# Two attentions whose value products move into the middle of the next unit, and a rotation whose keys' sum is shared between two engines

**Trace summary.** The page is one execution under the profiler, slowest core; times in us unless marked ns, Lnnn a source line. Parts: engine busy times, 40 slices in busy tenths (PEclk is TensorE's granted clock), DMA queues, the critical chain, the costliest instruction groups (busy, mean ns, idle before and its releaser), DMA issues.

```text
span 3787.3 us, 54999 instructions
## 1 busy us (share of the span) xinstructions
PE 2960.4 (78%) x18784; PEld 1860.4 (49%) x18784; DVE 2174.0 (57%) x5972; ACT 1530.8 (40%) x3837; POOL 267.7 (7%) x416
## 2 busy tenths in 40 slices
PE   4599998557977879997888973924656398999599
PEld 4444444545745734434665743913456244544344
DVE  1377776239758746758858752446423555566445
ACT  2466666135735624554645731201111122355222
POOL 2100000110000000000000003030022000011000
PEclk8899999789989988999999985966778699899699
DMA  4300000250100100001100112720055054000054
GB/s 139 109 1 1 1 1 1 79 151 3 38 28 7 32 17 1 1 1 36 24 23 19 35 62 83 208 82 3 34 167 147 16 117 101 1 1 1 4 117 107
DMA packets 98564, 189.48 MB, mean 50 GB/s; under 512 B 14976, under 2 KB 61184, under 8 KB 93696
## 3 DMA queue, kind: packets, MB, share of 16 engines
q1 hardware_dynamic: 89824, 168.76, 16.4%
q0 software_dynamic: 7424, 16.86, 1.5%
q10 hardware_dynamic: 1056, 0.52, 0.0%
HBM read 148.53 MB, written 20.53 MB: 45 GB/s over the span
## 4 chain that ended last, share of the span: by engine, by line
PE 63%; DVE 17%; DMA 5%; POOL 5%; issue 4%; ACT 3%; DVEq 2%; SPq 0%; POOLq 0%; ACTq 0%
PE ps L1589 6%; PE ps L937 5%; PE ps L1332 3%; PE ps L951 3%; PE ps L658 3%; PE ps L965 3%; PE ps L1600 3%; PE ps L633 3%; PE ps L2163 3%; PE ps L645 3%; PE ps L2231 2%; POOL slots_in L333 2%; POOL arena L339 2%; PE ps L2186 2%; DVE arena L2403 2%
## 5 line engine op out<-in xcount | busy, mean ns | idle before, releaser
L951 PE MATMUL ps<-arena 32*128 32x512 f32 (+3 forms) x1024 | 328.2, 581 | 10.1 <-ACT arena L1069 9.8
L937 PE MATMUL ps<-arena 32*128 32x512 f32 (+3 forms) x1024 | 327.4, 592 | 10.1 <-DVE arena L1120 5.0
L1069 ACT ACTIVATE arena<-ps 128x512 f32<-128x512 f32 (+3 forms) x384 | 198.9, 549 | 271.0 <-DVE ps L1156 139.5
L1589 PE MATMUL ps<-xT,arena 128*128 128x512 f32 x544 | 257.6, 597 | 1.4 <-ACT arena L233 1.4
L764 DVE TENSOR_REDUCE arena<-ps 128x2 f32<-128x1024 f32 x128 | 156.6, 1223 | 114.3 <-PE ps L633 109.9
L2138 PE MATMUL ps<-ident,arena 128*128 128x128 f32 x1024 | 148.9, 305 | 86.4 <-DVE arena L2416 83.9
L2138 PEld LDWEIGHTS ps<-ident,arena 128*128 128x128 f32 x1024 | 136.2, 214 | 132.1 <-DVE arena L2416 131.5
L2304 ACT ACTIVATE arena<-arena 128x128 f32<-128x128 f32 x512 | 198.2, 390 | 3.7 <-DVE arena L2432 3.5
L937 PEld LDWEIGHTS ps<-arena 32*128 32x128 f32 x1024 | 146.3, 197 | 105.6 <-DVE arena L1123 60.6
L2128 PE MATMUL ps<-arena,xT 128*128 128x512 f32 x384 | 183.0, 618 | 10.3 <-DMA arena<-in_lf_scales 7.7
L1622 ACT ACTIVATE arena<-ps 128x512 f32<-128x512 f32 x136 | 81.2, 597 | 264.2 <-PE ps L1589 260.4
(11 more groups left out here) (302 smaller groups left out, 6270.8 us busy)
## 6 DMA issues: line engine op xcount, KB each, us to landing
arena<-in_l_w SPq DMA_DIRECT2D x80, 512.0 KB, 4.5
arena<-gates_dram SPq DMA_DIRECT2D x64, 512.0 KB, 6.6
arena<-in_l_w SPq DMA_DIRECT2D x48, 514.0 KB, 4.7
arena<-arena SPq DMA_DIRECT2D x128, 128.0 KB, 2.4
arena<-slots_in SPq DMA_DIRECT2D x32, 256.0 KB, 3.0
arena<-in_l_w SPq DMA_DIRECT2D x34, 192.0 KB, 2.4
slots_out<-arena SPq DMA_DIRECT2D x20, 260.0 KB, 5.8
slots_in<-arena POOLq DMA_DIRECT2D x16, 256.0 KB, 10.8
```

Of the source, the lines that this page charges most:

```text
L937: pe.matmul(k.ps[:, MAX_BANKS[mm % len(MAX_BANKS)], 0:cols], b["q"][group(j), g, bt * SEQ + t * P:bt * SEQ + (t + 1) * P], b["k"][group(j) ...
L951: o = pe.matmul(k.ps[:, bank, first:SEQ], b["k"][group(j), g, bt * SEQ + t * P:bt * SEQ + (t + 1) * P], b["q2"][group(j), it % 2, first:SE ...
L1069: a.activation(to[:, first:SEQ], k.ps[:, bank, first:SEQ], ACT.Exp).then_inc(k.sem("fa_exp"), 1)
L1589: o = pe.matmul(k.ps[:, 4 + 2 * (step % 2) + half, :], weights(step)[:, half * P:(half + 1) * P], k.xT[:, g * GROUP:(g + 1) * GROUP], star ...
```

**Starting point.**

| what | value |
|---|---|
| time, median of 3 runs | 3786.74 us (3783.78 to 3797.51) |
| the profiled execution's own time | 3789.03 us |
| its span | 3787.3 us |
| PE busy | 2960.4 us (78%) |
| DVE busy | 2174.0 us (57%) |
| ACT busy | 1530.8 us (40%) |
| stretch 1452 to 1700 us, units of `attn1` | PE 246.53, DVE 168.46, ACT 144.91, clock 0.99 |
| stretch 3275 to 3526 us, units of `attn3` | PE 237.69, DVE 145.75, ACT 131.03, clock 0.88 |
| stretch 853 to 953 us, first rotation of four | PE 76.94, DVE 88.07, ACT 50.73, clock 0.95 |

**Task.**

```python
scores = jnp.einsum('bhqd,bhkd->bhqk', q, k) * scale
attn = jax.nn.softmax(scores + bias, axis=-1)
out = jnp.einsum('bhqk,bhkd->bhqd', attn, v)
```

```python
q = q * cos * scale + rotate_half(q) * sin * scale
k = k * cos / scale + rotate_half(k) * sin / scale
```

**Change tried.** In the flat attentions each unit's value products come by themselves, after the second of the four pairs of score products of the next unit. In the rotation VectorE adds only the upper half of the keys; the lower half is added by TensorE as the queries are, in place of two transposes.

```diff
@@ flat_pe
             turned_score(u, i)
-        if t % 2 == 0 and u:
-            values(u - 2)
-            values(u - 1)
+            if i == 1 and u:
+                values(u - 1)
         if t == 2 and it + 1 < BATCH * FSETS:
             turn_maxima(it + 1)
         if t == 0 and it >= 2:
             turn_out(it - 2)
-    values(FUNITS - 2)
     values(FUNITS - 1)
@@ local_pe
-            for c in range(PAIRS):
+            for c in range(PAIRS + PAIRS // 2):
                 for part in ("qr", "swp"):
-                    pe.matmul(k.ps[:, 6, c * P:(c + 1) * P], b[part][:, t % 2, c * P:(c + 1) * P], k.ident[:, :],
-                              start=(part == "qr"), stop=(part == "swp"))
-            for c in range(PAIRS):
+                    pe.matmul(k.ps[:, 6 + c // PAIRS, c % PAIRS * P:(c % PAIRS + 1) * P],
+                              b[part][:, t % 2, c * P:(c + 1) * P], k.ident[:, :], start=(part == "qr"), stop=(part == "swp"))
+            for c in range(PAIRS // 2, PAIRS):
                 o = pe.transpose(k.ps[:, 7, c * P:(c + 1) * P], b["qr"][:, t % 2, INNER + c * P:INNER + (c + 1) * P],
                                  k.ident[:, :])
@@ local_dve
-            keys = b["qr"][:, t % 2, INNER:2 * INNER]
-            v.tensor_tensor(keys, keys, b["swp"][:, t % 2, INNER:2 * INNER], ALU.add).then_inc(k.sem("lf_rotated"), 1)
+            keys = b["qr"][:, t % 2, INNER + INNER // 2:2 * INNER]
+            v.tensor_tensor(keys, keys, b["swp"][:, t % 2, INNER + INNER // 2:2 * INNER], ALU.add).then_inc(k.sem("lf_rotated"), 1)
```

**After the run.** The kernel now needs 3.8% more time.

The changed kernel takes 3930.83 us in the median (3926.01 to 3934.25, 4 runs), the kernel before, on the same chip, 3785.26 us. The ratio is 1.0375 (95% interval 1.0355 to 1.0396): slower by 146 us, where 41 us less were forecast.

The account below looks back on a forecast made before the run. VectorE was taken to pace the rotation, no engine to be full in the first attention, and causal exponentials to wait for VectorE's clamp. Gains 14 + 20 + 7 = 41 us, 3786.7 - 41 = 3746 us, range 3712 to 3780 us.

Parts of the forecast that it names:

- The rotation gains 12 to 17 us: Rotation: VectorE sets the pace; 256 columns less save about 0.26 us a tile over 64 tiles; 14 us in the middle.
- TensorE's added work just fits its idle time: Rotation: TensorE's some 0.7 us more a tile is just held by its 1.04 us wait, shortened by 0.26 us.
- Half a block of values is partly hidden behind two banks of scores: First attention: half a value block (0.96 us) partly hides behind two banks of scores (2 x 0.64 us) VectorE still has.
- each old block gives back 0.6 to 0.7 us: First attention: each two-unit value block, repeated 32 times, costs 0.6 to 0.7 us less; 20 us in the stage.
- The causal attention gains 7 us: Causal attention: the transposed-maxima wait costs 47.9 us, but exponentials wait for VectorE's clamp and values for GpSimd's mask; 7 us gained.
- The named part of it: Causal attention: the same wait for transposed maxima as in the first attention, 47.9 us in 15 places.
- The strongest way to a slower kernel: Mid-unit, values' wait for last exponential and mask stalls scores 128 times, about 0.4 us each: 51 us, 3824 us; slower 0.07.

**Why the prediction was wrong.**

**The main cause.** The change made the kernel 146 us slower because the moved value products ran into a copy. There is one PSUM bank for the output of an iteration. The change multiplies the first unit of an iteration with its values a unit and a half earlier, and that product opens the bank again; but ScalarE copies the last output out of it only after two exponentials of the second unit. TensorE therefore stood, 15 times in each attention, for 24.1 us in the first and 40.3 us in the causal one, with all score products behind the value products, so that VectorE and ScalarE ran dry as well. Before the change these value products came a unit and a half later, and none waited for the copy. With that copy alone issued two exponentials earlier the changed kernel took 3809.74 us instead of 3930.83. The first attention then lost nothing: 285.4 us, against 325.4 with the change and 286.7 before it. The causal one lost 37.5 us instead of 115.8.

**What made it large.** In the causal attention TensorE's granted clock fell from 0.85 of full speed to 0.61, which is a mix of its two levels, 1.2 and 2.4 GHz. That stage went from 290.1 to 405.9 us. With products of zero weights added ahead of the value products of three units in four, and every wait and its order kept, the stage took 359.0 us at 0.84: 47 us come back through more work. TensorE was busy for 316.07 us instead of 346.36 with 384 instructions more, and its waits for the copy fell only from 40.3 to 32.8 us, which leaves the clock as the cause of most of the 47 us. With the early copy, the added products brought the stage from 327.6 us (clock 0.69) to 302.5 us (0.94). With these products in both, the place of the copy still makes 56.5 us, its wait and its effect on the clock together (359.0 against 302.5 us). The Trainium skill, "TensorE: Matmul & The Clock Gate", section "A second HAM failure mode: psum-queue depth-cycling", describes a kernel that cycles through PSUM banks, whose TensorE is idle for short moments between groups often enough that the clock swings between its two levels. The trace agrees on the swing: within one run with the early copy, iterations of the same work took 15.98 us at a clock of 0.96 and 21.70 us at 0.58.

Now the steps of the prediction, one by one.

- *The rotation gains 12 to 17 us, and TensorE's added work just fits its idle time.* Right. A tile went from 6.11 to 5.84 us, TensorE's wait for the sum from 1.04 to 0.1 us, and the rotation alone made the kernel 0.3% faster (interval 0.19% to 0.41%), 11 us, just under the 12 to 17.
- *Half a block of values is partly hidden behind two banks of scores, and each old block gives back 0.6 to 0.7 us, 20 us in the first attention.* This step failed twice. It counted the durations of the value products and not what they wait for: I read the wait for the exponentials and the mask, and passed over the wait for the free output bank, which stands in the same function. And even with that wait gone the 20 us did not come: an iteration took 15.8 us as before the change. VectorE's waits only changed their place. Over the stage it had waited 20.1 us for scores and 75.5 us for the two kinds of transposes (29.3 for those of maxima, 46.2 for those of outputs), 95.6 us together; with the early copy it waited 73.8 us for scores and 24.4 for transposes, 98.2 us.
- *The causal attention gains 7 us.* It lost 115.8 us. The named part of it was right in direction: the wait for the transposed maxima fell from 47.9 to 8.6 us. The clock was not in my sum at all, though before the change the stage already ran at 0.85; it fell to 0.61.
- *The strongest way to a slower kernel: the wait for the last exponential and mask in mid unit, 51 us.* The side was seen, the main cause was another. The value products waited 7.0 us for the mask in the causal attention. With only the copy moved, the place in mid unit cost the first attention nothing: the weight loads of the value products waited 49.9 us for exponentials where it had been 34.2, and the stage took 285.4 us against 286.7. In the causal attention these waits did grow, from 28.3 to 50.2 us, and those for the mask from 0.6 to 9.6 us; what they cost there by themselves is not shown.

**What stays open.** With the early copy the causal stage still took 327.6 us, 37.5 us more than before the change. With the added products, at a clock of 0.94, 25.1 of these 37.5 us were gone. Which of the remaining gaps lowers the clock (the waits for exponentials and mask in mid unit are candidates), and whether another place of the value products would hold it without added work, was not tried. Nor was it tried what sets the 15.8 us of an iteration of the first attention, which came out alike before the change and with the early copy.

**What to carry to other kernels.**

When work is moved earlier, list every semaphore that it waits for, and ask of each who signals it, and where that signal stands in the order of its own engine; a buffer with one copy, whose release is queued behind other work, turns an earlier start into a stall of everything behind it. If a stage's granted clock is already below full, price a new gap of TensorE as a risk to the clock of the whole stage, not as its own length: here 40.3 us of waiting came with 115.8 us of loss. Work that fills a gap can then cost less than nothing, as the added products did here.

**What the runs showed of the hardware that was not expected.**

Added matmuls made the kernel faster. In the causal attention 384 more instructions, all with zero weights, took the whole kernel from 1.0375 to 1.0244 of the time before the change, and, with the copy of the output issued two exponentials earlier, from 1.0052 to 0.9985. And a shorter wait did not make the causal stage shorter: with the copy issued one exponential earlier TensorE waited 30.7 us for it instead of 40.3, but the clock was granted at 0.54 instead of 0.61, and the stage took 405.4 us instead of 405.9.
